# A causal attention block on one core: fourteen weight blocks per pair of heads through memory unnormalised, the division moved behind the product with the values

## The diff under test

Four things change together. The blocks of the second key tile go through memory as well, 14 per pair instead of 8, and TensorE turns 6 instead of 12; VectorE transposes the 14 in four instructions in two portions, and of the bank copies one of 512 columns by ScalarE and one of 256 by VectorE remain. GpSimd no longer multiplies the weights by the inverse sums: the bare exponentials are turned and multiplied by the values, and `attended`, now on VectorE, multiplies the product by the inverse sums as it leaves its bank. The sums stand there along the columns, so the inverse sums go to memory element by element and come back spread over 64 partitions per head (`rinvb`). The copy of k out of its bank moves from VectorE to ScalarE, and the bias of v is added by GpSimd. The order of the parts changes, and the loads of the experts' weights are spread over the first steps.

```diff
-    PT_COLS = 768
-    TURNED = [(h, i, j) for h in range(2) for i, j in ((1, 1), (2, 1), (3, 1), (2, 2), (3, 2), (3, 3))]
-    BLOCKS = 2 * TILES * P
+    PT_COLS = 384
+    TURNED = [(h, i, j) for h in range(2) for i, j in ((2, 2), (3, 2), (3, 3))]
+    MOVED = 7
+    BLOCKS = 2 * MOVED * P
...
-        "pe": [("scores", 1), ("scores", 2), ("scores", 0), ("scores", 3), ("turn", 0), ("turn", 1), ("turn", 2),
-               ("items", 0), ("project", 0), ("rows", 1), ("items", 1), ("values", 0), ("rows", 0)],
-        "act": [("scores", 1), ("scores", 2), ("scores", 0), ("turn", 0), ("items", 0), ("scores", 3), ("items", 1),
-                ("values", 0), ("rows", 0)],
-        "dve": [("rows", 0), ("scores", 1), ("scores", 2), ("scores", 0), ("scores", 3), ("blocks", 0), ("rows", 1),
-                ("inverse", 0), ("items", 0), ("turn", 1), ("turn", 2), ("inverse", 1), ("rows", 2), ("rows", 3)],
-        "pool": [("rows", 0), ("split", 0), ("inverse", 0), ("inverse", 1), ("rows", 1)],
+        "pe": [("scores", 1), ("scores", 2), ("scores", 0), ("turn", 0), ("scores", 3), ("turn", 1), ("values", 0),
+               ("items", 0), ("rows", 0), ("rows", 1), ("project", 0), ("items", 1)],
+        "act": [("scores", 1), ("turn", 0), ("scores", 2), ("scores", 0), ("scores", 3), ("items", 0), ("items", 1),
+                ("rows", 0)],
+        "dve": [("blocks", 0), ("values", 0), ("rows", 0), ("scores", 1), ("blocks", 1), ("scores", 2),
+                ("scores", 0), ("rows", 4), ("scores", 3), ("turn", 1), ("rows", 1), ("inverse", 0), ("inverse", 1),
+                ("rows", 2), ("rows", 3)],
+        "pool": [("split", 0), ("rows", 0), ("rows", 1)],
...
+            rinvb = sb(ctx, "rinvb", [P, 2, S])
...
+        rinv_dram = nc.dram_tensor("inverse_sums", (2, 2, TILES, P), F32, kind="Internal").ap()
...
+            def load_experts(s):
+                if s == 0:
+                    sp.dma_start(w1_raw[:, :].rearrange("p (e f) -> p e f", e=E), w1_d.rearrange("e h f -> h e f")).then_inc(ld_ffn, 16)
+                if s == 1:
+                    sp.dma_start(w2_raw[:, :].rearrange("p (e c h) -> p e c h", e=E, c=FC),
+                                 w2_d.rearrange("e (c p) h -> p e c h", p=P)).then_inc(ld_ffn, 16)
+                if s == 2:
+                    sp.dma_start(wg_sb[:, :].rearrange("p (r e) -> p r e", r=R), wg_d.rearrange("r h e -> h r e")).then_inc(ld_ffn, 16)
+                if s == 3:
+                    for t in range(TILES):
+                        sp.dma_start(bg_sb[:, :, t, :], bg_d.partition_broadcast(P)).then_inc(ld_ffn, 16)
             def blocks_step(b, s):
-                sp.wait_ge(dve_blocks, b * PAIRS + s + 1)
+                sp.wait_ge(dve_blocks, (b * PAIRS + s) * 2 + 2)
                 sp.sem_inc(sp_waited, 1)
                 after(sp, blocks_in, (b * PAIRS + s - 1) * 64)
                 sp.dma_start(blocks_dram[s % 2], blocks[:, :]).then_inc(blocks_out, 16)
+                sp.wait_ge(dve_rinv, (b * PAIRS + s) * 2 + 2)
+                sp.sem_inc(sp_waited, 1)
+                after(sp, rinv_in, (b * PAIRS + s - 1) * 32)
+                heads = slice(2 * s % 4, 2 * s % 4 + 2)
+                sp.dma_start(rinv_dram[s % 2].rearrange("h t p -> p (h t)"),
+                             rinv[:, heads, :].rearrange("p h t -> p (h t)"), allow_slow_non_contiguous=True).then_inc(rinv_out, 16)
                 sp.wait_ge(blocks_out, (b * PAIRS + s) * 16 + 16)
                 sp.sem_inc(sp_waited, 1)
                 after(sp, pe_pv, b * PAIRS + s - 1)
                 for j in range(4):
                     sp.dma_start(pt0[32 * j:32 * j + 32, s % 2, :, :],
                                  blocks_dram[s % 2].rearrange("(i a) (j x) -> j a i x", i=4, j=4)[j]).then_inc(blocks_in, 16)
+                sp.wait_ge(rinv_out, (b * PAIRS + s) * 16 + 16)
+                sp.sem_inc(sp_waited, 1)
+                after(sp, dve_att, b * PAIRS + s - 1)
+                for h in range(2):
+                    sp.dma_start(rinvb[DH * h:DH * (h + 1), s % 2, :],
+                                 rinv_dram[s % 2, h].rearrange("t p -> (t p)").partition_broadcast(DH)).then_inc(rinv_in, 16)
             for s in range(PAIRS):
                 blocks_step(0, s)
+                load_experts(s)
...
-                    after(pe, dve_item["k"], nth("k", pair, row))
+                    after(pe, act_item["k"], nth("k", pair, row))
                     if there(b):
-                        after(pe, dve_pt, (b * PAIRS + s) * 2)
+                        after(pe, dve_pt, b * PAIRS + s)
...
-                if j == 0:
-                    return pt0[:, pair % 2, :, :].rearrange("p i (h t x) -> p h t i x", h=2, t=TILES)[:, h, :, :, :]
-                start = (2 * pair + h) % 4 * PT_COLS + PT_OFF[j] - S
+                if j < 2:
+                    blocks_of = pt0[:, pair % 2, :, :].rearrange("p i (h t x) -> p h t i x", h=2, t=MOVED)[:, h]
+                    return blocks_of[:, 0:4] if j == 0 else blocks_of[:, 4:7]
+                start = (2 * pair + h) % 4 * PT_COLS + PT_OFF[j] - PT_OFF[2]
...
                 if there(b):
                     after(pe, act_pt, b * PAIRS + s + 1)
                 else:
-                    after(pe, act_att, row * PAIRS + pair)
+                    after(pe, dve_att, row * PAIRS + pair)
                     after(pe, act_pt, row * PAIRS + pair + 1)
-                after(pe, dve_pt, (row * PAIRS + pair) * 2 + 2)
+                after(pe, dve_pt, row * PAIRS + pair + 1)
...
             def turn(b, s, g):
                 if g == 0:
-                    after(pe, pool_prob, (b * PAIRS + s) * 2 + 2)
-                    after(pe, act_att, b * PAIRS + s - 1)
+                    after(pe, act_exp, (b * PAIRS + s) * 8 + 8)
+                    after(pe, dve_att, b * PAIRS + s - 1)
...
                     if part == "turn" and there(b):
+                        if s == 2 and i == 0 and there(b - 1):
+                            turn_gated(b - 1)
                         turn(b, s, i)
-                        if s == 2 and i == 2 and there(b - 1):
-                            turn_gated(b - 1)
...
+                if kind == "k":
+                    act.wait_ge(pe_item["k"], nth("k", index, row))
+                    nc.scalar.activation(k_sb[index % 2][:, :], bank[:, :], ACT.Identity,
+                                         bias=biasT[:, KB + index:KB + index + 1]).then_inc(act_item["k"], 1)
...
-            def attended(b, pair):
-                after(act, pe_pv, b * PAIRS + pair + 1)
-                after(act, pool_alo, b * PAIRS + pair - 1)
-                nc.scalar.activation(att[pair % 2][:, :], ps[4][:, :], ACT.Identity,
-                                     bias=biasT[:, VB + pair:VB + pair + 1]).then_inc(act_att, 1)
             def turned(b, s):
-                after(act, pe_t, (b * PAIRS + s) * 3 + 1)
+                after(act, pe_t, (b * PAIRS + s) * 2 + 1)
...
-            def key(index, row):
-                dve.wait_ge(pe_item["k"], nth("k", index, row))
-                nc.vector.tensor_scalar(k_sb[index % 2][:, :], ps[bank_of("k", index)][:, :], biasT[:, KB + index:KB + index + 1], None,
-                                        ALU.add).then_inc(dve_item["k"], 1)
+            def attended(b, pair):
+                after(dve, pe_pv, b * PAIRS + pair + 1)
+                dve.sem_inc(dve_waited, 1)
+                after(dve, rinv_in, (b * PAIRS + pair) * 32 + 32)
+                dve.sem_inc(dve_waited, 1)
+                after(dve, pool_alo, b * PAIRS + pair - 1)
+                dve.sem_inc(dve_waited, 1)
+                nc.vector.tensor_tensor(att[pair % 2][:, :], ps[4][:, :], rinvb[:, pair % 2, :], ALU.mult).then_inc(dve_att, 1)
...
-                bank = ps[4 + g][:, :]
+                bank = ps[4 + g][:, 0:256]
                 nc.vector.tensor_copy(pt_place(s, g), bank).then_inc(dve_pt, 1)
-            def turn_blocks(b, s):
-                after(dve, pool_prob, (b * PAIRS + s) * 2 + 2)
-                after(dve, blocks_out, (b * PAIRS + s) * 16)
+            def turn_blocks(b, s, n):
+                after(dve, act_exp, (b * PAIRS + s) * 8 + n * 4 + 4)
+                if n == 0:
+                    after(dve, blocks_out, (b * PAIRS + s) * 16)
                 dve.sem_inc(dve_waited, 1)
-                pair = prob[:, 2 * s % 4:2 * s % 4 + 2, :]
-                turned_to = blocks[:, :].rearrange("p (j h t x) -> p h t j x", j=4, h=2, t=TILES)
-                nc.vector.transpose(turned_to[:, :, 0:2, :, :], pair[:, :, 0:2 * P].rearrange("p h (t j x) -> p h t j x", t=2, j=4))
-                nc.vector.transpose(turned_to[:, :, 2:4, :, :], pair[:, :, P_OFF[2]:P_OFF[2] + 6 * P]
-                                    .rearrange("p h (t j x) -> p h t j x", t=2, x=32)[:, :, :, 0:4, :]
-                                    ).then_inc(dve_blocks, 1)
+                turned_to = blocks[:, :].rearrange("p (j h t x) -> p h t j x", j=4, h=2, t=MOVED)
```

(72 more changed lines are left out.)

## The program it belongs to

```python
def attn(h):                                   # h: (8, 512, 128), heads H = 16, d = 64
    q = einsum('bpm,hmd->bphd', h, Q_w) + Q_b  # k and v the same way
    logits = einsum('bqhd,bkhd->bhqk', q, k) / sqrt(64)
    logits = where(causal, -100000.0, logits)
    scores = softmax(logits, axis=-1)
    attn = einsum('bhqk,bkhd->bqhd', scores, v)
    return einsum('bqhd,hdm->bqm', attn, O_w) + O_b

h = layernorm(x) * (1 + ca) + sa
x = x + ga * attn(h)
h = layernorm(x) * (1 + cb) + sb
x = x + gb * more_forward(h)                   # 4 rounds, 4 experts of 128 -> 512 -> 128, top 2
```

## The kernel as it stood

| what | before |
|---|---|
| profiled execution: time, span | 1371.8 us, 1369.8 us |
| PE busy over the span | 1319.5 us (96%) |
| VectorE (DVE), ScalarE (ACT), GpSimd (POOL) busy | 1039.8, 1029.9, 652.6 us |
| 200 to 400 us (attention): PE, DVE, ACT, POOL busy | 197.59, 165.04, 146.46, 139.51 us |
| same stretch: granted TensorE clock, DMA share, GB/s | 1.00, 0.34, 114 |
| 600 to 660 us (passage to the experts): PE busy, clock | 46.23 us, 0.89 |
| `prob_blocks<-blocks` x64, 512 KB: issue to landing | 2.6 us |
| `pt<-prob_blocks` x256, 128 KB each: issue to landing | 3.0 us |

### One profiled run, no edit

One profiled execution on the slowest core, in us unless ns is written; L12 is line 12 of the kernel. 1 busy time (PEld: TensorE's weight loads), 2 busy tenths in 40 slices (PEclk: granted clock), 3 DMA queues, 4 the chain that ended last, 5 costly groups with the idle time before them and its releaser, 6 DMA issues.

```text
span 1369.8 us, 26980 instructions
## 1 busy us (share of the span) xinstructions
PE 1319.5 (96%) x6874; PEld 981.6 (72%) x6874; DVE 1039.8 (76%) x2938; ACT 1029.9 (75%) x2374; POOL 652.6 (48%) x891
## 2 busy tenths in 40 slices
PE   6699999999999999996999999999999999999998
PEld 4366666666666666654788888788887888888887
DVE  6578878787878888775777777777677777777776
ACT  5477776777777777774788888778887888888886
POOL 5376766667677667665233333232323333333332
PEclk9899999999999999998999999999999999999999
DMA  7333333333333333331101011101121111211011
GB/s 197 94 124 109 109 124 108 122 109 118 113 108 120 111 109 121 123 109 47 62 32 62 32 65 45 63 31 61 41 67 36 59 53 40 70 39 63 31 62 47
DMA packets 84029, 110.80 MB, mean 81 GB/s; under 512 B 18853, under 2 KB 57306, under 8 KB 83930
## 3 DMA queue, kind: packets, MB, share of 16 engines
q1 hardware_dynamic: 83786, 109.41, 24.7%
q10 hardware_dynamic: 144, 0.39, 0.1%
HBM read 73.86 MB, written 35.91 MB: 80 GB/s over the span
## 4 chain that ended last, share of the span: by engine, by line
PE 84%; DVE 7%; issue 4%; DMA 2%; POOL 1%; ACT 1%; SPq 1%; DVEq 0%; POOLq 0%; ACTq 0%
PE bank L538 10%; PE bank L513 9%; PE bank L641 8%; PE bank L643 8%; PE bank L658 8%; PE bank L642 8%; PE bank L657 8%; PE bank L656 8%; PE bank L554 5%; PE bank L457 4%; PE bank L459 4%; PE bank L458 4%; DMA prob_blocks<-blocks 1%; DVE neg_s L894 1%; DVE norm L937 1%
## 5 line engine op out<-in xcount | busy, mean ns | idle before, releaser
L1093 DVE TENSOR_TENSOR hid_lo<-bank,hid_hi 128x512 fp32r<-128x512 f32 x512 | 344.6, 689 | 162.2 <-ACT hid_hi L816 158.1
L811 ACT ACTIVATE bank<-bank,biasT 128x512 f32<-128x512 f32 x512 | 342.2, 669 | 111.9 <-PE bank L643 109.0
L1319 POOL TENSOR_TENSOR cur<-cur,share 128x512 f32<-128x512 f32 x127 | 164.3, 1294 | 488.4 <-DVE share L1101 477.8
L1255 POOL TENSOR_SCALAR prob<-prob,rinv 128x256 f32<-128x256 f32 (+3 forms) x512 | 262.3, 536 | 184.8 <-DVE rinv L919 184.8
L755 ACT ACTIVATE prob<-neg_s,negmax 128x256 f32<-128x256 f32 (+3 forms) x512 | 281.5, 552 | 42.3 <-DVE negmax L894 41.9
L894 DVE CUSTOM_DVE_ANT_0 neg_s<-bank,mask 128x256 f32<-128x256 f32 (+3 forms) x512 | 220.1, 487 | 102.7 <-PE bank L513 97.7
L816 ACT CAST hid_hi<-bank 128x512 fp32r<-128x512 f32 x512 | 295.2, 614 | 0.0
L641 PE MATMUL bank<-cur_hi,w_hi 128*128 128x512 f32 x512 | 202.8, 396 | 5.3 <-DVE hid_lo L1093 4.7
L643 PE MATMUL bank<-cur_hi,w_lo 128*128 128x512 f32 x512 | 201.1, 393 | 0.0
L642 PE MATMUL bank<-cur_lo,w_hi 128*128 128x512 f32 x512 | 201.0, 393 | 0.0
L658 PE MATMUL bank<-hid_hi,w_lo 128*128 128x512 f32 x508 | 197.8, 389 | 0.0
(11 more groups left out here) (151 smaller groups left out, 1982.4 us busy)
## 6 DMA issues: line engine op xcount, KB each, us to landing
prob_blocks<-blocks SPq DMA_DIRECT2D x64, 512.0 KB, 2.6
pt<-prob_blocks SPq DMA_DIRECT2D x256, 128.0 KB, 3.0
cwb<-expert_weights SPq DMA_DIRECT2D x128, 256.0 KB, 3.7
expert_weights<-cwT SPq DMA_DIRECT2D x128, 2.0 KB
out_x<-x_sb SPq DMA_DIRECT2D x7, 256.0 KB, 2.3
w_raw<-in_L_ffn_W SPq DMA_DIRECT2D x1, 1024.0 KB, 12.7
prob<-in_L_attn_Q_w SPq DMA_DIRECT2D x1, 512.0 KB, 5.8
prob<-in_L_attn_K_w SPq DMA_DIRECT2D x1, 512.0 KB, 7.4
```

The costliest lines, as they stand in the source:

```text
L811: nc.scalar.activation(ps[c][:, :], ps[c][:, :], ACT.Gelu_apprx_tanh, bias=biasT[:, b1:b1 + 1]).then_inc(act_hid, 1)
L1093: nc.vector.tensor_tensor(hid_lo[n % 2][:, c, :], ps[c][:, :], hid_hi[n % 2][:, c, :].bitcast(F32), ALU.subtract).then_inc(dve_lo, 1)
```

## Timing with the edit

The edit cost 28.2% of the run time.

The changed kernel takes 1757.31 us (median of four runs, 1747.11 to 1768.27) against 1371.65 us of the kernel before on the same chip: the ratio is 1.2815, with a 95% interval of 1.2785 to 1.2845. That is 386 us slower, where about 23 us faster was forecast. The profiled execution has a span of 1766.5 us.

What follows compares the result with a forecast made beforehand. It took TensorE to bound the attention, busy 197.59 of 200 us, and summed 1372.6 - 49 + 16 + 13 - 3 to about 1349 us. The range was 1324 to 1392 us, 8 times in 10.

Steps and rivals of the forecast that it cites:

- The path through memory grows to 9 to 10 us, 13 us in all: Blocks' store and loads: 9 to 10 us where a shorter step leaves about 9; some 0.2 us a step, 13 us added.
- The other side: 12 us or more on that path, 1439 us: Elements and larger blocks make TensorE wait 1.6 us a step, about 1439 us; slower by over 0.2% had chance 0.19.
- TensorE bounds the attention, and six transposes fewer save 0.77 us a step, 49 us: Attention, 64 steps: 6 of 12 transposes removed from TensorE at 0.128 us each, all on the path, 49 us saved.
- VectorE's load stays the same, its slack halves, 16 us: Attention: slack of 1.5 us a step halves; VectorE overruns in steps with layer norm work, 2 us a row, 16 us added.
- Loading the experts later saves 3 us at the head: Head of the kernel: loading the experts' weights later may save 3 us.
- GpSimd's lost work was off the path: Attention: the work taken from GpSimd was not on the path; no term in the sum.

## Afterwards

### Why the prediction was wrong

The main cause of the outcome is the store of the inverse sums to memory as 1,024 single elements of 4 bytes in each of the 64 steps. With that store in rows of 32 bytes, and everything else as it was, the changed kernel took 1434.8 instead of 1757.3 us: 322 of the 386 us. Added alone to the old kernel, the elements made 1644.8 us of 1371.2. With 1,024 pieces of 64 bytes of other data stored in their place, the old kernel took 1377.7 us.

Step by step:

- *The path through memory grows to 9 to 10 us, 13 us in all.* Here the prediction broke. It priced the elements as a little more traffic, taken from the shape of the transfer and not from any row; with them it took 17.6 us from the store's issue to the product that needs the blocks. The trace before had no store of single elements, and that should have widened the range. Without them the path was 9.9 us in the step looked at, as estimated, but 896 instead of 512 KB each way cost 30 us (1428.2 against 1398.4, both with no inverse sums through memory), more than twice the estimate.
- *The other side: 12 us or more on that path, 1439 us.* The right mechanism, at a fraction of its size: the sum had 1.6 us of wait a step, and the steps of the changed kernel take about 15 instead of 9 us. The store of the blocks, issued ahead of the elements, landed in 9.5 instead of 2.6 us, and the loads behind it began at 10 to 110 GB/s, where they reach 354 without the elements. TensorE then waited in nearly every step, and its granted clock fell with it. While it stood 3.3 us, from 411.5 to 414.9 us, the clock fell to 0.50, the 1.2 GHz level; from 420.0 to 424.3 us it was still 0.52, and the product with the values took 4.42 us. From 424.3 us, after this stretch without a pause, it was 1.00 again, the 2.4 GHz level, at which the same product takes 2.38 us (404.7 to 407.0 us). TensorE is busy 1436.6 us in the changed kernel and 1324.2 us, with the same instructions, once the elements are rows. The clock is a consequence here: with rows it was 1.00 from 200 to 600 us.
- *TensorE bounds the attention, and six transposes fewer save 0.77 us a step, 49 us.* Wrong in size, and the bound moved. With no inverse sums through memory and 512 KB each way the kernel still took 1398.4 us, not about 1323. In a step of that run in which TensorE does not wait, 8.80 us pass, against 8.89 before. The price of a transpose, 0.128 us, was the busy time of a run of twelve, 1.53 us, divided by twelve; by their starts twelve take 1.28 us, while six, cut into runs of four and two between the scores, take 0.96, and the cut scores take 0.20 us more. So the order that comes with the change left 0.1 us of the step, and a wait of 1.2 us a row for ScalarE's copy used that up too. That the short runs are the reason is read from the two traces; no run put the old order back.
- *VectorE's load stays the same, its slack halves, 16 us.* The load was right (1048.4 us busy against 1039.8), and so, nearly, was the size of the loss, but by luck: the mechanism is another. VectorE stands still at each of the five returns of its loop over the six middle rows, 3.7 to 3.8 us from its last instruction to its next in the run with 512 KB and no inverse sums through memory. In the old order the minima come first behind the return, and they waited for TensorE anyway; no stand of VectorE in those rows was longer than 2.8 us. Now the blocks and the division come first, TensorE's transposes wait for the division, and a step of about 9 us becomes up to 12.4 us, part of it at the lower clock. In that run this cost 17.5 us.
- *Loading the experts later saves 3 us at the head.* With 512 KB each way and no inverse sums through memory the kernel was 5.7 us behind the old one at the end of the first row. The first product with the values started 13.5 us earlier, but the four small loads of the gates' biases, now among the first steps, held a store of blocks for 19.9 us, and one step took 25.2 instead of 8.6 us.
- *GpSimd's lost work was off the path.* That was right: GpSimd falls from 652.6 to 435.0 us busy, and from 200 to 600 us of the old kernel TensorE had not waited for it. The division on VectorE does harm by its place behind the loop's return, and the traces show no other.

The Trainium skill, "DMA: Bandwidth & Descriptors", section Specifications, says that a transfer below 512 bytes is done as read, modify and write. No trace here shows such a read. The measured costs differ between two sizes that both lie below 512 bytes: 4 bytes cost 274 us for 4 KB a step, 64 bytes cost 6 us for 64 KB a step. The same page, section Queues, rings and completion order, says that a semaphore's write lands only after every earlier write from that DMA engine. Here something issued later held a landing up as well: the elements were issued 0.5 us behind the blocks, whose store landed after 9.5 us with them and after 4.0 us with rows in their place.

The losses of the changed kernel, taken off one after another, are 322 us for the single elements, 7 us for the rest of the inverse sums' way, 30 us for the larger blocks, and 26 us that stay; together 385 us. The last 26 us are read from one trace and not taken off by a run: 17.5 us at the returns of VectorE's loop, 5.7 us in the first row, and about 3 us elsewhere in the rows, where the six transposes fewer gave nothing back.

### What to carry to other kernels

Don't store a small tensor to memory element by element inside a loop: 4 KB in 4-byte writes held up the stores and loads of 1.8 MB around it. Keep each partition's values together in the store (128 rows of 32 bytes, with the loads that spread them, cost 7 us). The values then come back in another order, so they must be turned on the chip before or after; no run here tried that, and its price is open. Price an instruction that is taken out of a run by the starts before and after it, not by its busy time, and look at what an engine does first behind its loop's branch: what others wait for should not stand there. A transfer that is moved away from the head is not gone; look at which store or load it will stand in front of.

### What the hardware showed that was not expected

- 1,024 writes of 4 bytes land after 9.9 us when they are issued behind the loads, 1,024 of 64 bytes after 2.9 us (in the old kernel), 128 of 32 bytes after 3.7 us.
- A store already issued lands about 5.5 us later (9.5 against 4.0 us) when single elements are issued 0.5 us behind it. The small packets are through by 422.5 us in the step looked at, and then no packet starts for some 4 us. What the memory does in that time isn't in the trace and stays open.
- Four loads of 8 KB each, in small pieces, landed after 14.4 us in the median, and the 512 KB store issued behind them after 19.9 us instead of 3.2.
- At the return of its loop VectorE stands still for 3.1 to 3.4 us with the inverse sums stored in rows (214 GB/s of transfers in the stretch), 3.7 to 3.8 us with 512 KB each way and no inverse sums through memory (110 GB/s), 4.1 to 4.7 us with 896 KB (185 GB/s). So it is not the traffic alone; what it waits for isn't shown.
- Cutting TensorE's runs of scores and transposes into four cost 0.5 us a step, most of the 0.6 us that six transposes take within a run. This is read from two steps.
